# A wavelet kernel with twelve input buffers, half tiles from the middle of batch 2, and later moment sums

## The diff under test

The ring of x buffers grows from 10 to 12. The stash of `z` is laid out on 128 partitions, ranges 0 and 1 in the lower 64 and the others in the upper, which shortens it to 18 tiles of 32; `FIRST[2]` is 14, and `TILES - FIRST[2]` is 18. Behind the loads of batch 0 the first four residuals and x units 8 to 11 are issued in turn, with the extra array of batch 1 after the second pair; the extra arrays of batches 2 and 3 are loaded at the first unit of batches 1 and 2. `LIGHT` comes out as (2, 2): from unit 2 of batch 2 on, all tiles are done in halves and the channel products follow range by range, as in batch 3. The moment sums stand before range 2 of unit 6 instead of before range 0.

```diff
-RING = 10
+RING = 12
+SUMS_RANGE = 2
 FRONT = (RING % UNITS, RING % UNITS + 1)
+LIGHT = ((B * UNITS - 1 - RING) // UNITS, (B * UNITS - 1 - RING) % UNITS - 1)
...
-        stash = sb("stash", [P // 2, TILES, QUARTERS * CO])
+        stash = sb("stash", [P, TILES - FIRST[2], QUARTERS * CO])
...
+        def stash_of(j):
+
+            a, t0 = (0, FIRST[j]) if j < 2 else (P // 2, FIRST[j] - FIRST[2])
+            return stash[a:a + P // 2, t0:t0 + WIDTHS[j], :]
...
-            for v in range(RS):
+            for v in range(RING - UNITS):
                 load_resid(v)
-            for v in range(UNITS, RING):
-                load_x(v)
+                load_x(UNITS + v)
+                if v == 1:
+                    load_extra(1)
             for v in range(ALL):
                 b, u = divmod(v, UNITS)
-                if u == 0 and b + 1 < B:
+                if u == 0 and 1 <= b < B - 1:
                     load_extra(b + 1)
...
             def in_halves(b, n, j):
 
-                return b + 1 == B or n + 1 == STRIPS or (b, n) == (0, 0) or j >= 3
+                return (b, n) >= LIGHT or n + 1 == STRIPS or (b, n) == (0, 0) or j >= 3
...
-                    if n == SUMS_UNIT and b + 1 < B:
-                        moment_sums(b + 1)
                     for j in range(RANGES):
+                        if n == SUMS_UNIT and j == SUMS_RANGE and b + 1 < B:
+                            moment_sums(b + 1)
...
-                            for r in (j,) if b + 1 == B else BEHIND[j]:
+                            for r in (j,) if (b, n) >= LIGHT else BEHIND[j]:
                                 channels(b, n + 2, r)
```

More of the change, by code:

```diff
@@ L63 @@
 SUMS_UNIT = UNITS - 2
+SUMS_RANGE = 2
 STATS = [(0, 1), (2, 3), (4,), (5,), (6,), (7,), (), ()]
 RS = 4
+assert RING - UNITS == RS
 ALL = B * UNITS
@@ L484, in keep_first @@
                 t0, t1 = FIRST[j], FIRST[j] + WIDTHS[j]
-                nc.scalar.activation(stash[:, t0:t1, :].rearrange("p t c -> p (t c)"),
+                nc.scalar.activation(stash_of(j).rearrange("p t c -> p (t c)"),
                                      z[0:64, t0:t1, :].rearrange("p t c -> p (t c)"), ACT.Copy).then_inc(stashed, 1)
@@ L492, in put_kept @@
                 t0, t1, c = FIRST[j], FIRST[j] + WIDTHS[j], (QUARTERS - 1) * CO
-                nc.scalar.activation(z[0:64, t0:t1, 0:c], stash[:, t0:t1, CO:], ACT.Copy)
-                nc.scalar.activation(z[0:64, t0:t1, c:], stash[:, t0:t1, 0:CO], ACT.Copy).then_inc(z_ready, 1)
+                nc.scalar.activation(z[0:64, t0:t1, 0:c], stash_of(j)[:, :, CO:], ACT.Copy)
+                nc.scalar.activation(z[0:64, t0:t1, c:], stash_of(j)[:, :, 0:CO], ACT.Copy).then_inc(z_ready, 1)
             def std(b):
```

## The program it belongs to

```python
# x: (4, 256, 256, 256) float32, h: 8 taps
def _recon_axis(s, w, h0, h1, axis):          # s, w: the two halves along the axis
    ...                                       # wrap P = 3 values round, upsample by 2
    y = _corr_valid(up[0], h0) + _corr_valid(up[1], h1)
    return jnp.moveaxis(y, -1, axis)
def _L0_conv_ref(x, h):
    ...
    for axis in range(1, x.ndim):
        s, w = jnp.split(out, 2, axis=axis)
        out = _recon_axis(s, w, h0, h1, axis)
    return out
def _gn(v, G=32, eps=1e-5):                   # mean and variance over H, W and 8 channels
    ...
    return ((g - m) / jnp.sqrt(s + eps)).reshape(v.shape)

x = x + _L0_conv_ref(_gn(x), L0_conv_h)
```

## Where the time went without the edit

| what | value |
|---|---|
| median of 3 runs | 426.54 us (425.47 to 432.86) |
| the profiled execution | 425.36 us, span of its slowest core 423.8 us |
| spans of the 8 cores | 415.1 to 423.8 us, mean granted clock 0.988 to 0.999 |
| TensorE matmul busy | 360.6 us (85%), 6200 instructions |
| VectorE busy | 243.9 us (58%) |
| ScalarE busy | 196.1 us (46%) |
| DMA | 119.47 MB, mean 282 GB/s |
| chain that ended last | TensorE 76%, DMA 9%, SyncE queue 5%, issue 5% |

### Its profile

How to read it: one execution, slowest core, us unless ns; L and a number is a source line. 1 busy time by engine, 2 the same in 40 slices (tenths; PEclk the granted TensorE clock), 3 DMA queues, 4 the chain that set the end, 5 groups by cost and what they waited for, 6 DMA issues and landing times.

```text
span 423.8 us, 14958 instructions; the slowest of 8 cores (415.1 to 423.8 us)
## 1 busy us (share of the span) xinstructions
PE 360.6 (85%) x6200; PEld 347.8 (82%) x6200; DVE 243.9 (58%) x535; ACT 196.1 (46%) x376; POOL 20.4 (5%) x42
## 2 busy tenths in 40 slices
PE   0000897999999989999997989999999789999996
PEld 0000887999998989999997988999999689999996
DVE  2788755996655519974627519974665313333334
ACT  0010053444445595433435594444447567455461
POOL 0000300000000000000000000000000000000000
PEclk9999998999999999999998999999999989999999
DMA  7999999959999999999999999999997644566624
GB/s 203 325 336 337 342 342 322 300 134 367 329 323 297 276 326 304 321 330 321 324 318 288 320 247 334 337 319 340 324 327 249 192 164 154 211 235 229 227 103 200
DMA packets 17922, 119.47 MB, mean 282 GB/s; under 512 B 2496, under 2 KB 3008, under 8 KB 6976
## 3 DMA queue, kind: packets, MB, share of 16 engines
q1 hardware_dynamic: 13392, 86.01, 66.1%
q0 software_dynamic: 4464, 32.51, 19.1%
HBM read 84.95 MB, written 33.55 MB: 280 GB/s over the span
## 4 chain that ended last, share of the span: by engine, by line
PE 76%; DMA 9%; SPq 5%; issue 5%; DVE 3%; ACT 1%; DVEq 0%; ACTq 0%
PE ps_hw L415 49%; PE ps_c L392 26%; DMA x_ring<-x 9%; SPq L285 3%; SPq L287 2%; ACT z L478 1%; DVE records L525 1%; PE ps_stat L354 1%; DVE dev L593 0%; PE ps_stat L369 0%; DVE resid L656 0%; DVE dev L597 0%; DVE sums L562 0%; DVE dev L595 0%; SPq L271 0%
## 5 line engine op out<-in xcount | busy, mean ns | idle before, releaser
L415 PE MATMUL ps_hw<-m_hw,z 128*64 128x112 f32 (+1 forms) x3296 | 235.2, 266 | 3.5 <-issue 3.0
L478 ACT ACTIVATE z<-ps_c 64x448 f32<-64x448 f32 (+1 forms) x310 | 157.0, 507 | 156.8 <-PE ps_c L392 153.0
L415 PEld LDWEIGHTS ps_hw<-m_hw,z 128*64 128x64 f32 (+1 forms) x3296 | 218.2, 152 | 9.1 <-issue 5.1
L656 DVE TENSOR_TENSOR resid<-ps_hw,resid 128x496 f32<-128x496 f32 (+2 forms) x160 | 99.0, 619 | 135.4 <-PE ps_hw L415 133.1
L392 PE MATMUL ps_c<-mc_full,x_ring 115*64 115x96 f32 x2816 | 140.0, 248 | 11.2 <-issue 8.7
L392 PEld LDWEIGHTS ps_c<-mc_full,x_ring 115*64 115x64 f32 x2816 | 127.6, 138 | 16.6 <-issue 16.2
L525 DVE BATCH_NORM_STATS2 records<-x_ring 128x6 f32<-128x512 f32 (+1 forms) x192 | 114.1, 637 | 25.8 <-DMA x_ring<-x 25.7
L346 POOL DMA_DIRECT2D out<-resid x31 | 16.7, 537 | 349.2 <-DVE resid L660 349.2
L354 PE MATMUL ps_stat<-shares,ones 128*128 128x18 f32 (+1 forms) x16 | 3.4, 291 | 33.6 <-DVE shares L567 33.6
L354 PEld LDWEIGHTS ps_stat<-shares,ones 128*128 128x128 f32 x16 | 2.6, 203 | 34.4 <-issue 33.8
L423 PE MATMUL ps_hw<-ones 128*128 128x128 f32 x64 | 9.7, 324 | 11.1 <-DVE records L525 11.1
(11 more groups left out here) (27 smaller groups left out, 24.7 us busy)
## 6 DMA issues: line engine op xcount, KB each, us to landing
resid<-resid_in SPq DMA_DIRECT2D x32, 1024.0 KB, 15.7
out<-resid POOLq DMA_DIRECT2D x31, 1024.0 KB, 11.8
x_ring<-x SPq DMA_DIRECT2D x18, 1408.0 KB, 14.9
x_ring<-x SPq DMA_DIRECT2D x6, 896.0 KB, 13.6
x_ring<-x SPq DMA_DIRECT2D x8, 640.0 KB, 19.8
x_extra<-extra SPq DMA_DIRECT2D x4, 1200.0 KB, 21.1
x_ring<-x SPq DMA_DIRECT2D x6, 768.0 KB, 18.8
x_ring<-x SPq DMA_DIRECT2D x8, 512.0 KB, 16.4
```

Of the source, the lines that this page charges most:

```text
L415: mm = nc.tensor.matmul(ps_hw[g % BANKS_HW][at:at + step, i * OWN:i * OWN + N1], z[:, FIRST[j] + i, at:at + step], m_hw[:, (n + 1) % 2, :] ...
L478: ins = nc.scalar.activation(to[:, :, q, :], src[q * 64:q * 64 + 64, 0:n * CO].rearrange("p (n c) -> p n c", c=CO), ACT.Copy)
L656: ins = nc.vector.tensor_tensor(r, src[:, 0:size], r, ALU.add)
```

## On the chip

New time over old: 1.0066, so slower.

The changed kernel takes 427.38 us (median of 20 runs, 424.36 to 459.92) against 426.39 us (20 runs of the kernel before, taken beside it). The ratio is 1.0066, 95% interval 1.0039 to 1.0094: about 2.8 us slower by the ratio and 1.0 us by the two medians, where 7.5 us less was forecast. The profiled execution has spans of 415.4 to 422.7 us, core 0 the slowest.

The account below looks back on a forecast made before the run. TensorE was taken to bound the kernel from 80 us on, with DMA close beside it until about 320 us. 426.5 - 6 (half tiles) - 2 (moment sums) gave 418.5, plus half a microsecond for stalls: 419.0 us, range 413.5 to 424.5.

Parts of the forecast that it names:

- 1.25 us for each of units 2 to 6: Batch 2, TensorE: half tiles take 9.78 us a unit against 11.03 with whole tiles, about 6 us in all.
- half a microsecond: Whole kernel: allowance for new short stalls, added to 418.5 us to give 419.
- The moment sums, credited with 2 us on the median core: Unit 6: a later place and x loads further ahead remove waits, some 4 us on one core, 2 us of the median.
- the later place costs nothing: Unit 6: moving the sums later is free, because VectorE takes the moments only behind range 2 anyway.
- The two further buffers: Near 85 us: bytes move forward into the 134 GB/s hole, keeping DMA ahead; alone this saves nothing on TensorE.
- The way to the other side: Batch 2: late residual rows or instruction supply stall TensorE, the clock falls behind each gap; 428 us, no separate chance given.

## Looking back

### Why the prediction was wrong

The forecast was 419.0 us, faster; the change made the kernel 0.66% slower, 427.4 us. Units 2 to 6 of batch 2 were to win 6 us and lost 1 us (51.6 us before, 52.6 us after, the sum of the medians of the cores): 7 of the 8 us between forecast and result.

- **Main cause.** Half tiles were switched on while the x and residual loads still filled the DMA engines (share 1.0). TensorE's own instructions, fetched over the same engines in blocks of 256, then came too late: it stopped for up to 3 us inside a group of matmuls, and on seven of the eight cores the clock fell to 1.2 GHz behind one of these stops. The first such unit took 14.8 us in place of 11.3 on the median core, the next 11.5 in place of 11.0: 4 us lost, against 3 us won in the three units after them. Put back to whole tiles alone, the changed kernel took 427.2 us, ratio 0.9994 to before in place of 1.0066. Half tiles alone in the old kernel made it slower, ratio 1.0041. With most bytes taken out of the loads around the switch, half tiles took 417.6 us and whole tiles 422.7 us, and the stall was gone. That last pair shows that the traffic makes the stall. That it acts by delaying instruction blocks is shown by the places: in all eight kernels traced every stop of over 1 us without a semaphore before it, 365 of them, stands at the same place of a stretch of 256 instructions, and in the changed kernel each of them ended 2.2 to 3.1 us after a 16 KB instruction packet began to move.

- **The step that failed: "1.25 us for each of units 2 to 6".** The rate was read from batch 3, where the DMA engines are about half busy, and was carried to units where they are full. The rate was right where its condition held: 9.8 us in units 4 and 5 of the changed kernel (share 0.55), and 5.1 us for the whole stretch with the loads cut. The instructions of a unit were never counted: 216 matmul records, each with its weight load, in place of 176, in 9.8 us in place of 11.0. So TensorE uses up 256 instructions in about 5.6 us in batch 3, and in 7 to 9 us with whole tiles. Stalls of exactly this kind stood in the trace of the kernel before, in the half tiles of unit 7 of batch 2, where the DMA share was 0.96 from 336 to 338 us (start us, us, what):

```profile
335.07 1.29 PE ps_c L392 x30
336.35 4.05 issue
340.41 0.96 PE ps_c L392 x9
```

  The forecast named them and gave new ones half a microsecond. The two units with half tiles on full engines had 4.1 us of gaps as the mean of the cores, and the lower clock behind them cost further time.

- **The moment sums, credited with 2 us on the median core.** They were to stand later in unit 6, where their records are ready. On core 3, from which some 4 us were read, that came out: units 5 and 6 of batch 1 went from 22.22 to 18.25 us. On the median core less than half of the 2 us came: unit 5 of batch 1, which ends at the sums in the old order, went from 12.1 to 11.3 us, and unit 6 from 6.98 to 7.22 us. Unit 5 of batch 0 went from 12.9 to 11.9 us too, but its gaps had been inside groups and not at the sums, and with half tiles alone, and so the old first two batches, it took 11.8 us. That the later place costs nothing held nearly, but for the 0.24 us in unit 6.

- **The two further buffers, which were to keep DMA ahead and cost nothing.** They did fill the hole near 85 us. But bytes asked for earlier are bytes ahead of others in the queue: the residual of unit 7 of batch 0 landed in 20 to 24 us in place of 14 to 16, VectorE and then TensorE waited for it, and the unit took 18.1 us in place of 16.0 (18.5 to 20.4 us in four further kernels with the same first two batches). With the residual issued ahead of x it landed in 14 to 19 us and the unit was back at 16.4 us on the median core. Without the half tiles, buffers, order and sums together came out even (0.9994, 0.9968 to 1.0020); which waits won elsewhere paid for unit 7 is not shown.

- **The way to the other side** was named: late residual rows or instruction supply, with the clock falling behind each gap, at 428 us. Both came, at 427.4 us, though the late residual came in batch 0 from the deeper ring and not in batch 2 from faster units, and the clock did not fall behind each gap. The forecast did not believe it: its range ended at 424.5 us.

- **What stays open.** A block does not stall whenever the engines are full, and what decides which one does was not found. No run moved the places of the blocks in the program. Nor was the last unit looked into: from its first matmul to the end of the span it took 10.1 us before and 11.0 us after on the median core, though its matmuls took 6.3 us in both.

### What to carry to other kernels

A faster form of an inner loop that issues more instructions per microsecond needs its instructions delivered. Before carrying its rate from one stage to another, compare the DMA share of the two stages, look for idle time inside groups that wait for nothing, and see whether these stops stand a multiple of 256 instructions apart. Here halves were worth 1.25 us a unit at a DMA share near 0.5 and cost 3.5 us in the first unit at a share of 1.0.

A deeper ring of prefetch can make the loads behind it slower: here two more x buffers took a residual load of 1 MB from 14 to 16 us to 20 to 24 us. When the DMA engines are full, decide first which load is needed next, and issue the one with the near deadline ahead of the one with slack.

### What the runs showed of the hardware

TensorE's instruction stream is itself traffic with a deadline: 50 packets of 16 KB before and 52 after, under 1% of the bytes, and yet stops of up to 3 us when one is late (4.4 us at most in the old kernel with half tiles). Behind most of the long ones came a stretch at the lower clock (0.52 on core 0), but not behind all: on core 1 it stayed at 1.00 behind a stop of 2.97 us.

Such stops are rare where the DMA engines are not full. Over all eight kernels and all cores from 80 us on, a block that was begun after 3 us with a DMA share under 0.7 was over 1 us late in 3 of 742 cases; after a share of 0.9 or more, in 240 of 1,603. At such a share the mean stop was 0.19 us in units 0 to 5 with whole tiles (666 cases) and 0.68 us in those with half tiles (93 cases).

The Trainium skill, "DMA: Bandwidth & Descriptors", section "Queues, rings and completion order", says that each DMA engine goes round the queues it has work for a packet at a time. By that the instruction queue has a turn of its own. The runs show that this did not keep its blocks on time: the same TensorE program had gaps of 4.1 us, as the mean of the cores, in the first two units of half tiles with a DMA share of 1.0 in the first of them, and none over 0.15 us on any core with the loads cut and the share near 0.3.

Halves of 64 columns, with the channel products following range by range, beat tiles of 128 columns (9.78 against 11.03 us for a unit), although each tile then takes twice as many instructions. No run here parts the halves from the order of the products.
